# Graph attention: high and low features side by side in one 512-column matmul

**Profile.** One profiled execution on the slowest core, in us unless ns is written; L12 is line 12 of the kernel. 1 busy time (PEld: TensorE's weight loads), 2 busy tenths in 40 slices (PEclk: granted clock), 3 DMA queues, 4 the chain that ended last, 5 costly groups with the idle time before them and its releaser, 6 DMA issues.

```text
span 2138.6 us, 42573 instructions
## 1 busy us (share of the span) xinstructions
PE 2103.4 (98%) x14182; PEld 1869.9 (87%) x14182; DVE 1516.6 (71%) x3311; ACT 943.0 (44%) x2223; POOL 879.5 (41%) x953
## 2 busy tenths in 40 slices
PE   6999999999999999999999999999999999999997
PEld 3888888888888888888888888888888889999996
DVE  3966666666666666666666666666666579999998
ACT  4544444444444444444444444444444444444343
POOL 3533333333333333333333333333333247777776
PEclk8999999999999999999999999999999999999999
DMA  7011000000000000000000000000000123333332
GB/s 282 21 31 31 30 29 29 29 29 30 32 31 29 29 29 29 29 29 29 29 29 29 29 29 29 29 29 29 29 29 30 70 87 135 123 137 123 129 136 89
DMA packets 62678, 117.26 MB, mean 55 GB/s; under 512 B 5680, under 2 KB 5808, under 8 KB 62640
## 3 DMA queue, kind: packets, MB, share of 16 engines
q1 hardware_dynamic: 62640, 116.78, 16.0%
HBM read 83.20 MB, written 33.55 MB: 55 GB/s over the span
## 4 chain that ended last, share of the span: by engine, by line
PE 95%; DVE 2%; POOL 1%; issue 1%; ACT 0%; DMA 0%; POOLq 0%; SPq 0%; DVEq 0%; ACTq 0%
PE t_ps L499 12%; PE h_ps L485 11%; PE h_ps L486 11%; PE h_ps L487 11%; PE t_ps L500 11%; PE t_ps L501 11%; PE h_ps L587 3%; PE h_ps L589 3%; PE h_ps L588 3%; PE t_ps L603 2%; PE t_ps L601 2%; PE t_ps L602 2%; PE x_ps L466 2%; PE t_ps L466 1%; PE h_ps L466 1%; PE x_ps L576 1%
## 5 line engine op out<-in xcount | busy, mean ns | idle before, releaser
L1254 POOL TENSOR_TENSOR h_lo<-h_full,h_hi 128x256 fp32r<-128x256 f32 x512 | 397.5, 776 | 1049.4 <-ACT h_hi L779 1044.6
L485 PE MATMUL h_ps<-g_hi,wh_hi 128*128 128x256 f32 x2048 | 587.1, 287 | 1.2 <-DVE g_lo L985 0.8
L487 PE MATMUL h_ps<-g_hi,wh_lo 128*128 128x256 f32 x2048 | 578.1, 282 | 0.0
L486 PE MATMUL h_ps<-g_lo,wh_hi 128*128 128x256 f32 x2048 | 576.9, 282 | 0.0
L1060 DVE TENSOR_SCALAR h_full<-h_full 128x256 f32<-128x256 f32 x512 | 189.4, 370 | 451.6 <-ACT h_full L744 448.6
L744 ACT ACTIVATE h_full<-h_ps 128x256 f32<-128x256 f32 x512 | 196.1, 383 | 519.0 <-PE h_ps L487 518.9
L485 PEld LDWEIGHTS h_ps<-g_hi,wh_hi 128*128 128x128 f32 x2048 | 387.9, 189 | 36.8 <-POOL wh_lo L1248 1.1
L486 PEld LDWEIGHTS h_ps<-g_lo,wh_hi 128*128 128x128 f32 x2048 | 387.8, 189 | 29.9
L499 PE MATMUL t_ps<-wo_hi,h_hi 128*128 128x512 f32 x1024 | 411.8, 402 | 0.0
L500 PE MATMUL t_ps<-wo_lo,h_hi 128*128 128x512 f32 x1024 | 405.4, 396 | 0.0
L501 PE MATMUL t_ps<-wo_hi,h_lo 128*128 128x512 f32 x1024 | 399.2, 390 | 0.0
(11 more groups left out here) (168 smaller groups left out, 3673.5 us busy)
## 6 DMA issues: line engine op xcount, KB each, us to landing
attn<-in_x_t SPq DMA_DIRECT2D x64, 256.0 KB, 2.8
mid<-o_buf SPq DMA_DIRECT2D x64, 256.0 KB, 2.0
o_in<-mid SPq DMA_DIRECT2D x32, 512.0 KB, 3.7
x_again<-in_x SPq DMA_DIRECT2D x32, 512.0 KB, 4.3
out<-res SPq DMA_DIRECT2D x64, 256.0 KB, 2.0
x_raw<-in_x SPq DMA_DIRECT2D x62, 256.0 KB, 2.6
wt_raw<-in_w_heads_t SPq DMA_DIRECT2D x4, 1024.0 KB, 9.2
wh_raw<-in_w_heads SPq DMA_DIRECT2D x4, 1024.0 KB, 14.2
```

The source lines that it names most:

```text
L485: mm(to, w_hi, g_hi[:, h, ft, :], start=ft == 0, stop=False)
L486: mm(to, w_hi, g_lo[:, h, ft, :], start=False, stop=False)
L487: last = mm(to, w_lo, g_hi[:, h, ft, :], start=False, stop=ft == FT - 1)
L1254: tt(h_lo[:, v % RING, :], h_full[:, v % RING, :], h_hi[:, v % RING, :].bitcast(F32), ALU.subtract)\
```

**Old kernel.**

| | before |
|---|---|
| time, median of 3 | 2140.19 us (2139.59 to 2142.61) |
| profiled execution: time, span | 2140.37 us, 2138.6 us |
| PE (TensorE matmul) busy | 2103.4 us, 98% |
| PEld (weight load) busy | 1869.9 us, 87% |
| DVE (VectorE) busy | 1516.6 us, 71% |
| ACT (ScalarE) busy | 943.0 us, 44% |
| POOL (GpSimd) busy | 879.5 us, 41% |
| PE share of the chain that ended last | 95% |
| ACT L744, exponential, 512 times | 383 ns each |
| DVE L1060, minimum, 512 times | 370 ns each |
| DVE L1062, maximum, 512 times | 425 ns each |
| ACT L779, rounding to h_hi, 512 times | 419 ns each |
| POOL L1254, h_lo, 512 times | 776 ns each |

**Reference program.**

```python
def _gat_heads(x, adj, W, a):            # [B,N,F], [H,F,O], [H,2O] -> [B,H,N,O]
    Wh = jnp.einsum('bnf,hfo->bhno', x, W)
    f1 = jnp.einsum('bhno,ho->bhn', Wh, a[:, :O])
    f2 = jnp.einsum('bhno,ho->bhn', Wh, a[:, O:])
    e = f1[:, :, :, None] + f2[:, :, None, :]
    e = jnp.where(e > 0, e, LEAKY_ALPHA * e)
    e = jnp.where(adj[None, None] > 0, e, NEG_INF)
    return jnp.einsum('bhnm,bhmo->bhno', jax.nn.softmax(e, axis=-1), Wh)

h = jax.nn.elu(_gat_heads(x, adj, W_heads, a_heads))          # 4 heads
h = jnp.transpose(h, (0, 2, 1, 3)).reshape(B, N, -1)
out = jax.nn.elu(_gat_heads(h, adj, W_out[None], a_out[None])[:, 0])
y = jnp.maximum(out @ w1 + b1, 0.0) @ w2 + b2 + out
result = layernorm(x + layernorm(y) * ln_gamma + ln_beta)
```

**Modification.** The two parts of g become the halves of one tile `g_both`. For each feature tile, one matmul with the high weights takes both halves and writes 512 columns of the bank, and one with the low weights adds to the first 256. ScalarE copies the second half to SBUF, VectorE adds the first, and the ELU reads the sum. The copy of a tile stands before the rounding of the tile before it; on VectorE, from tile 3 on and beyond the first chunk, the side work (moved into `between`, same content) stands between the sum and the minimum. TensorE's wait for a free bank is now on the sum instead of the ELU.

```diff
+        h_sum = sb("h_sum", [P, 2, T])
...
-        g_hi = sb("g_hi", [P, NH, FT, T], F32R)
-        g_lo = sb("g_lo", [P, NH, FT, T], F32R)
+        g_both = sb("g_both", [P, 2, NH, FT, T], F32R)
...
+        g_hi, g_lo = (g_both[:, k, :, :, :] for k in range(2))
@@ TensorE, gather @@
                 elif u == 1:
-                    after(pe, h_elu, c * TILES)
+                    after(pe, h_summed, c * TILES)
@@ TensorE, head @@
-                to = h_ps[v % 2][:, 0:T]
+                both = h_ps[v % 2][:, :].rearrange("p (k n) -> p k n", k=2)
                 if 0 in parts:
-                    after(pe, h_elu, c * TILES + v - 1)
+                    after(pe, h_summed, c * TILES + v - 1)
...
-                    mm(to, w_hi, g_hi[:, h, ft, :], start=ft == 0, stop=False)
-                    mm(to, w_hi, g_lo[:, h, ft, :], start=False, stop=False)
-                    last = mm(to, w_lo, g_hi[:, h, ft, :], start=False, stop=ft == FT - 1)
+                    if ft == 0:
+                        mm(both, w_hi, g_both[:, :, h, ft, :], start=True, stop=False)
+                    mm(both[:, 0, :], w_lo, g_hi[:, h, ft, :], start=False, stop=False)
+                    if ft:
+                        last = mm(both, w_hi, g_both[:, :, h, ft, :], start=False, stop=ft == FT - 1)
@@ ScalarE @@
+            def h_round(c, v):
+                act.wait_ge(h_elu, c * TILES + v + 1)
+                act.activation(h_hi[:, v % RING, :], h_full[:, v % RING, :], copy).then_inc(h_hi_done, 1)
...
                 for v in range(TILES):
-                    act.wait_ge(h_ps_done, c * TILES + v + 1)
-                    after(act, t_done, c * TILES + v - LAG)
-                    act.activation(h_full[:, v % RING, :], h_ps[v % 2][:, 0:T], exp).then_inc(h_exp, 1)
+                    n = c * TILES + v
+                    act.wait_ge(h_ps_done, n + 1)
+                    after(act, h_elu, n - 1)
+                    act.activation(h_sum[:, v % 2, :], h_ps[v % 2][:, T:2 * T], copy).then_inc(h_low_done, 1)
+                    if v:
+                        h_round(c, v - 1)
+                    act.wait_ge(h_summed, n + 1)
+                    after(act, t_done, n - LAG)
+                    act.activation(h_full[:, v % RING, :], h_sum[:, v % 2, :], exp).then_inc(h_exp, 1)
...
-                    act.wait_ge(h_elu, c * TILES + v + 1)
-                    act.activation(h_hi[:, v % RING, :], h_full[:, v % RING, :], copy).then_inc(h_hi_done, 1)
                     if first and v == 4:
                         f_rows_out(c + 1)
+                h_round(c, TILES - 1)
@@ VectorE @@
-                    dve.wait_ge(h_exp, c * TILES + v + 1)
-                    full = h_full[:, v % RING, :]
+                    n = c * TILES + v
+                    full, total = h_full[:, v % RING, :], h_sum[:, v % 2, :]
+                    early = not first and v >= LAG
+                    dve.wait_ge(h_low_done, n + 1)
+                    tt(total, h_ps[v % 2][:, 0:T], total, ALU.add).then_inc(h_summed, 1)
+                    if early:
+                        between(c, par, v, first, last)
+                    dve.wait_ge(h_exp, n + 1)
                     ts(full, full, 1.0, -1.0, ALU.min, ALU.add).then_inc(h_min, 1)
-                    dve.wait_ge(h_min, c * TILES + v + 1)
-                    tt(full, h_ps[v % 2][:, 0:T], full, ALU.max).then_inc(h_elu, 1)
+                    dve.wait_ge(h_min, n + 1)
+                    tt(full, total, full, ALU.max).then_inc(h_elu, 1)
+                    if not early:
+                        between(c, par, v, first, last)
```

More of the change, by code:

```diff
@@ L101, in build @@
         attn_t_lo = sb("attn_t_lo", [P, CP, NH, N], F32R)
-        sb("unused_attn_t", [P, CP, NH, N])
+        h_sum = sb("h_sum", [P, 2, T])
         sb("unused_attn_t_too", [P, CP, NH, N])
@@ L202, in build @@
         g_ps, g_hi_done, g_lo_done = sem("g_ps"), sem("g_hi_done"), sem("g_lo_done")
+        h_low_done, h_summed = sem("h_low_done"), sem("h_summed")
         h_ps_done, h_exp, h_min, h_elu, h_hi_done, h_lo_done, t_done = (
@@ L1051, in wo_rest, with between @@
                 tt(wo_lo[:, k, :], wo_raw[:, k, :], wo_hi[:, k, :].bitcast(F32), ALU.subtract).then_inc(wo_lo_done, 1)
+            def between(c, par, v, first, last):
+                if first:
+                    for k in wo_tiles(v):
+                        wo_rest(k)
+                if not first:
+                    if v < CP:
+                        logits2_of(c - 1, 1 - par, v)
+                    if v == 3:
+                        t_rest(c - 1, 1 - par, 0)
+                    if v == 4:
+                        scores2(c - 1)
+                    if v == 6:
+                        normalise2(c - 1)
+                    if v == 9:
+                        attn2_t_rest(c - 1)
+                    if v == 11:
+                        t_rest(c - 1, 1 - par, 1)
+                    if v == 12:
+                        out_elu(c - 1, 0)
+                    if v == 14:
+                        out_elu(c - 1, 1)
+                if not last:
+                    if first and v in (1, 2):
+                        x_t_rest(1, (v - 1,))
+                    if v == (6 if first else 4):
+                        logits_out(c + 1)
+                    if v == (8 if first else 6):
+                        raw_scores(c + 1)
+                        leaky(c + 1)
+                    if v == (9 if first else 7):
+                        masked(c + 1)
+                    if v == (9 if first else 8):
+                        highest(c + 1)
+                        below_highest(c + 1)
+                    if v == (10 if first else 9):
+                        sums_of(c + 1)
+                    if v == (11 if first else 10):
+                        softmaxed(c + 1)
+                    if v == 13:
+                        attn_t_rest(c + 1, 0)
+                    if v == 14:
+                        attn_t_rest(c + 1, 1)
+                    if v == 15 and has_second(c):
+                        x_t_rest(c + 2)
+                elif v >= TILES - FT:
+                    weights_rest(v - (TILES - FT))
             def iteration(c, par, first, last):
@@ L1056, in iteration @@
                 for v in range(TILES):
-                    dve.wait_ge(h_exp, c * TILES + v + 1)
-                    full = h_full[:, v % RING, :]
-                    ts(full, full, 1.0, -1.0, ALU.min, ALU.add).then_inc(h_min, 1)
-                    dve.wait_ge(h_min, c * TILES + v + 1)
-                    tt(full, h_ps[v % 2][:, 0:T], full, ALU.max).then_inc(h_elu, 1)
[L1063 to L1107, removed]
```

**Forecast.** TensorE, busy 98% of the span and 95% of the chain, was taken to bound the kernel. 2140 - 11 + 42 + 34 = 2205 us, set to 2198 us for possible slack, range 2155 to 2235 us.

**After the run.** Slower: a run takes 8.9% more time than it did.

The changed kernel took 2330.7 us (2328.2 to 2334.5, 4 runs) against 2141.0 us before: ratio 1.089, 95% interval 1.0877 to 1.0903, so 190 us or 8.9% slower. The forecast was 2198 us with a range to 2235 us: the direction held, the size did not.

What follows compares the result with a forecast made beforehand.

Steps and rivals of the forecast that it cites:

- the two waits: TensorE waiting before the spread matmuls, 42 us, and at the head matmul needing the last residual of g, 34 us.
- The matmuls: 11 to 12 us off the path: Head matmuls: a feature tile goes from 0.355 to 0.349 us, saving 11 to 12 us over 2048 feature tiles.
- First place, the spread matmuls: Before the spread matmuls: GpSimd's diagonal products start some 1.4 us later, TensorE waits as long; 30 chunks, 42 us.
- Second place, the features g: ScalarE's first rounding of g starts about 1.9 us later; TensorE loses about 1.1 us in each of 31 chunks, 34 us.
- Two places have no slack: Only the spread matmuls and the rounding of g lack slack for the new order; ScalarE and VectorE idle on average.
- slack that it might have counted too tightly: The two delays may partly overlap in slack, so the forecast is 2198 us instead of the sum of 2205 us.

**Why the prediction was right in direction and too small.**

**The main cause.** The added copy and sum, and the order they brought, made TensorE wait in places that had no slack. In the steady part the weight loads of a chunk waited 5.6 us more than before, some 170 us over the kernel, and TensorE's clock fell after the longest of these waits, which cost 43 us more. With the new matmuls alone in the old kernel the time was 2127.9 us against 2142.2 us, so the 190 us are not the matmuls' but those of what surrounds them. The larger part is the order: with the side work of only tiles 4, 14 and 15 put back behind their ELU, the changed kernel took 2212.7 us, 118 us less.

**The step that failed.** The forecast rested on the two waits alone, 76 us together, took both too short, and put every other wait and the clock at nothing. By the loads' waits the two were worth about 67 and 55 us, the other waits about 47 us, and the clock 43 us, less 14 us for the matmuls; together that is a little more than the 190 us measured.

**The matmuls: 11 to 12 us off the path. Right.** The prediction priced a matmul by the step from its start to the next one's, 0.118 us for 256 columns and 0.231 us for 512, and so expected almost nothing from one matmul less. The matmuls alone measured 14 us. 2048 weight loads of 0.19 us each went and gave back no more than that: the columns stayed, 768 a feature tile. The Trainium skill, page "TensorE: Matmul & The Clock Gate", section "Wait — 56ns, not 53.3ns?", puts a fixed cost of about 2.5 ns on each matmul at the full clock beside its columns; the steps here leave 2 x 0.118 - 0.231 = about 5 ns for one matmul less, so the order of size agrees and the measured number decides.

**First place, the spread matmuls: 1.4 us a chunk, 42 us. Right place and right path, too small.** The prediction said that GpSimd's two diagonal products, which the spread matmuls read, come late because GpSimd must first subtract tile 4, whose minimum, maximum and rounding now stand behind VectorE's side work. The wait measured 2.07 us a chunk. With the side work of tile 4 alone put back behind its ELU it fell to 1.19 us and the time to 2280.2 us, so the order had cost about 0.9 us. From the end of the side work to the first product it took 1.9 us. What the step left out is what comes ahead of tile 4. The maximum of tile 3 now has both inputs in SBUF and took 1.55 us beside x_lo, GpSimd's subtraction for the next chunk's x, where it took 0.42 us beside the same instruction with one input in PSUM. In the one steady chunk in which it kept 0.43 us, the wait was 1.48 us instead of about 2.1 us. With neither the order nor that stretch the wait was still 1.17 us (the kernel with tiles 4, 14 and 15 put back, chunks with a short maximum). In those chunks the minimum of tile 4 took 0.75 us instead of 0.29 us; that the rest belongs to the copy, the sum and their hand-overs is argued, as no run removes them alone. The Trainium skill, page "SBUF — State Buffer", section "SBUF: two separate sides", says that VectorE with two SBUF inputs and a GpSimd instruction that reads SBUF exclude each other for the whole instruction. The trace agrees: the maximum began 0.02 us after x_lo (1.29 us) and ended 0.28 us after it, and where the maximum kept 0.43 us, x_lo took 1.58 us.

**Second place, the features g: 1.1 us a chunk, 34 us. Right cause, too small and one instruction off.** The prediction said that ScalarE would begin to round g about 1.9 us later, behind the work of tile 15, and that TensorE would wait at the head matmul that needs the last residual of g. The wait measured 1.58 us, before the fourth group of the gather matmuls, which waits for the first residuals of g, and the weight loads waited only 3.2 us in 11 chunks of the steady part before that head matmul. The rounding began 2.9 us later, 3.9 us after the first gather matmul instead of 1.0 us. The step counted tile 15 and left out tile 14: before rounding that tile, and so before tile 15's exponential, ScalarE waited 1.51 us for its maximum, which stood behind VectorE's side work too. With the side work of tiles 14 and 15 behind their ELU the rounding began after 1.55 us, the wait was gone and the time 2255.1 us, 76 us less. Copy and sum were still there, so the order was the cause here.

**No term for the clock: missed, 43 us.** The sum added waits and let TensorE run at full clock between them. The mean granted clock went from 0.993 to 0.975: 27 stretches of 3.41 us ran at 1.2 GHz, most of them beginning 0.1 to 1.5 us after matmuls resumed from one of the two long waits. The clock follows these waits: with tile 4 put back the mean was 0.988, with 14 and 15 0.984, with all three 0.993 as in the old kernel. The Trainium skill, "TensorE: Matmul & The Clock Gate", section "A second HAM failure mode: psum-queue depth-cycling", tells of the like in another kernel: short idle spells between groups of matmuls, frequent enough, make the clock oscillate, and changing the clock between the bursts costs throughput. The trace agrees in kind: waits of about 2 us were followed by stretches at 1.2 GHz, 43 us in sum.

**"Two places have no slack": there were more.** The prediction named no others. Weight loads also waited 0.6 us a chunk ahead of tile 3's head matmuls, whose bank is free only after the sum of tile 1, 0.5 us for GpSimd's product of the second attention, and 0.2 us each for ScalarE's copy of the next chunk's logits and for the last residual of g. Together that is some 1.6 us a chunk.

**The range.** The forecast then took 7 us off its sum of 2205 us for slack that it might have counted too tightly, and ended its range at 2235 us. Nothing in the rows asked for that, and every omitted term had the other sign.

**What stays open.** With tiles 4, 14 and 15 put back the kernel still takes 2212.7 us, 85 us above the matmuls alone. Its weight loads waited 3.1 us a chunk against 0.6 us there, which is about 80 of the 85 us; half of it is the wait before the spread. What makes these remaining waits was not parted by a run. Nor was it tried whether placing GpSimd's x_lo elsewhere would help the changed kernel; with the three tiles put back, the stretched maximum no longer changed the wait before the spread (1.19 against 1.17 us).

**What to carry to other kernels.**

Where one engine is busy 98% of the time, price an added instruction by the next deadline behind it and not by its engine's idle share: here 0.42 us of VectorE and 0.38 us of ScalarE a tile, with side work moved ahead of the ELU, made the weight loads wait 5.6 us more a chunk. When an operand moves from PSUM to SBUF, look at what GpSimd runs beside that instruction, since its duration in the old trace may no longer hold: here 0.42 us became 1.55 us. And to a sum of new TensorE waits add a term for the clock that may fall after them.

**What was not expected of the hardware.**

- A 128x256 maximum of two SBUF operands went from 0.43 to 1.55 us when a GpSimd subtraction started 0.02 us ahead of it; over 512 tiles the mean was 531 ns against 425 ns with one PSUM operand. The two can also come out the other way: in one chunk the subtraction started 0.01 us ahead, the maximum took 0.43 us and the subtraction 1.58 us. The minimum in place, with one SBUF input, was stretched too: 1.39 us instead of 0.29 us beside the same subtraction, in the kernel with all side work behind the ELU.
- TensorE mostly dropped to 1.2 GHz while matmuls ran without a gap, 0.1 to 1.5 us after the end of a wait of 1.7 to 2.4 us, and three times at the end of such a wait. Not every such wait was followed by a drop. Kernels whose waits in the steady part were at most 1.2 or 1.3 us a piece kept a mean of 0.993.
